# Two expert choices alternate with the next sequence's statistics, and their ranks move behind the next input and output products

## The chip, the cores and the metric

One core of a Trainium2 chip runs the whole program. The metric is the device time of one execution in microseconds, median of several runs. The engines are TensorE (PE), VectorE (DVE), ScalarE (ACT), GpSimd (POOL) and SyncE (SP, which issues DMAs).

## The reference, cut to what matters

The input is 4 sequences of 1024 tokens of 128 values. Three residual stages follow each other, each on a layer norm of the running sum:

```
x = x + 0.5 * ffn(layernorm(x))      # 8 experts, the best 2 of each token, weights by softmax
x = x + lru(layernorm(x))            # linear recurrence with a complex diagonal, along the sequence
x = x + 0.5 * ffn(layernorm(x))      # the same experts again
```

In `ffn`, `logits = x @ router_w.T + router_b`; the two largest are chosen, and each token goes through its two experts (`silu(h1) * h2` between two products). In `lru`, an input product `Bu`, a scan `xs[t] = Lambda * xs[t-1] + Bu[t]`, and an output product `Re(C xs) + D x`.

## The kernel before, in words

The kernel sorts the (token, expert) pairs: each token's row is sent to a place in DRAM that belongs to its expert, and the experts then work through 39 tiles of 256 rows. To know the place, a sequence's choice (`choose`: the two largest logits, as one-hot rows `oh`) is followed on TensorE by `rank` (products with triangles and ones that count the earlier rows of each expert) and on VectorE by `slots` (place from rank, written to `slot_i`). `row_weights` makes the two softmax weights out of the exponential that ScalarE forms from `dif`, the difference of the two largest logits (`exp_dif`).

The change lies in the part between the first and the second expert stage, where the recurrence of sequences g = 0 to 3 runs and the second expert stage's rows are made. Each engine has its order written out by hand, and semaphores tie them.

- VectorE, for each g: `add_recurrence(g)` adds the output products to the residual; `measure` takes the statistics of the next layer norm (8 `bn_stats`, 8 `bn_aggr`); `scales` makes the reciprocal root in ten linked steps, the last of which writes `shift` and releases ScalarE; for g = 1, 2 `row_weights(g-1)` and `slots(g-1)` take turns with `scales`; then `recurrence(g+1)` (the scan), `row_parts(g)` and `choose(g)`. `linked` makes the next step of a chain wait for the last one's end; `together` takes one step of each chain in turn, so that one chain's wait is another's work.
- TensorE, for each g: `bu(g+1)` (input product), `cx(g+1, True)` (the output product's part that comes from the tokens), the transposes of the normalised rows (`transpose_rows`) and `logits(g)`, `cx(g+1, False)` (the part that comes from the states of the scan), `rank(g)`, and the transposes of the recurrence's rows for g+2.
- ScalarE, for each g < 3: `normalise` and `transposed` for the expert rows (copies of the transposes out of PSUM to `xnt`), `high_part`, `normalise` for the recurrence's rows of g+2, `exp_dif(g)`, and then `transposed` for the recurrence's rows of g+2, which `bu(g+2)` reads:

```
normalise(number["lru", 0, g + 2])
exp_dif(1, g)
transposed(number["lru", 0, g + 2])
```

- GpSimd sends the rows of g by 16 indirect DMAs (`send_row`). Sending g begins when `slots(g)` is done; before the 7th it waits for the logits of g+1, before the 13th for the ranks of g+1. It makes 42 sends ahead of the first expert tile's results.

Lines by which to follow: L594 `normalise`, L608 `transposed`, L632 `exp_dif`, L829 and L832 `measure`, L845 to L854 `scales`, L881 to L899 `choose`, L920 to L930 `slots`, L1181 `add_recurrence`, L1350 transposes, L1365 `logits`, L1384 to L1389 `rank`, L1461 `bu`, L1480 and L1484 `cx` from tokens and from states, L1509 the first product of an expert tile, L529 and L546 POOL's sends.

Of the kernel before, what the change touches and what calls it, by code (L numbers as in the profile page):

```python
# [14 lines left out]
BATCH, SEQ = 4, 1024  # L15
TOK = BATCH * SEQ
GT = SEQ // P
# [20 lines left out]
AHEAD_2 = 10  # L38
FIRST_PAUSE, SECOND_PAUSE = 6, 12
APART = 3  # L40
LATE = BATCH - 1
RANKED, LISTED = 5, 10
HALVES = 2 * BATCH
# [17 lines left out]
def macaron_block(nc, x, nu_log, theta_log, b_re, b_im, c_re_t, c_im_t, d_vec, gamma_log,  # L61
                  router_t, router_b, w1_t, b1_t, w2_t, b2, out):
    ctx = ExitStack()
    with ctx:
# [11 lines left out]
        xres = sb("xres", [P, BATCH, GT, P])  # L76
# [4 lines left out]
        bn = sb("bn", [P, GT, 6])  # L81
        mv = sb("mv", [P, 4, GT, 2])
# [220 lines left out]
        order = [("ffn", 0, g) for g in range(BATCH)]  # L303
# [449 lines left out]
        def _(dve):  # L753
# [16 lines left out]
            def together(*chains):  # L770

                chains = list(chains)
                while chains:
                    for chain in list(chains):
                        if next(chain, "ended") == "ended":
                            chains.remove(chain)

            V = nc.vector
# [46 lines left out]
            def measure(n):  # L825

                kind, f, g = order[n]
                for t in range(GT):
                    ins = V.bn_stats(bn[:, t, :], xres[:, g, t, :])  # L829
                link(ins)  # L830
                for t in range(GT):
                    ins = V.bn_aggr(mv[:, n % 4, t, :], bn[:, t, :])  # L832
                link(ins)

            def scales(n, count):

                if n + count > 2:

                    dve.wait_ge(s_xn, 2 * (n + count - 2))
                of = slice(n % 2, n % 2 + count)  # L840
                seen_of = mv[:, n % 4:n % 4 + count, :, :]

                r, r_i = rstd[:, of, :], rstd[:, of, :].bitcast(I32)
                v, minus_half_root, product = [newton[:, i, of, :] for i in range(3)]
                yield from linked(V.tensor_scalar(v, seen_of[:, :, :, 1], EPS, None, ALU.add))  # L845
                yield from linked(V.tensor_scalar(r_i, v.bitcast(I32), -0.5, float(0x5f3759df), ALU.mult, ALU.add))
                yield from linked(V.scalar_tensor_tensor(minus_half_root, v, -0.5, r, ALU.mult, ALU.mult))
                for step in range(3):
                    yield from linked(V.tensor_tensor(product, minus_half_root, r, ALU.mult))
                    ins = V.scalar_tensor_tensor(r, product, 1.5, r, ALU.add, ALU.mult)  # L850
                    if step < 2:
                        ins = V.scalar_tensor_tensor(minus_half_root, product, 1.5, minus_half_root, ALU.add, ALU.mult)
                    yield from linked(ins)
                V.scalar_tensor_tensor(shift[:, of, :], seen_of[:, :, :, 0], -1.0, r, ALU.mult, ALU.mult)\  # L854
                    .then_inc(s_rstd, count)
# [46 lines left out]
            def row_weights(f, g):  # L902
                q = f * BATCH + g
                if (f, g) == (1, LATE):
                    yield from exponential(edif[:, q % 2, :], dif[:, q % 2, :], GT)
                else:

                    dve.wait_ge(s_edif, q + 1)
                yield from linked(V.tensor_scalar(den[:, :], edif[:, q % 2, :], 1.0, 2.0 * WS * WS, ALU.add, ALU.mult))
                yield from linked(V.reciprocal(wk[:, 0, :], den[:, :]))  # L910
                yield from linked(V.tensor_tensor(wk[:, 1, :], wk[:, 0, :], edif[:, q % 2, :], ALU.mult))
                for k in range(TOPK):
                    ins = V.tensor_copy(rows[:, k, g, :, P + 1:P + 2], wk[:, k, :].unsqueeze(2))
                yield from linked(ins)
# [376 lines left out]
            for f in range(2):  # L1291
                if f > 0:
                    for g in range(2):
                        add_outputs(0, g)
                        statistics(number["lru", 0, g])
                    add_outputs(0, 2)
                    measure(number["lru", 0, 2])
                    recurrence(0)
                    add_outputs(0, 3)
                    measure(number["lru", 0, 3])  # L1300
                    for g in range(BATCH):

                        ffn = number["ffn", 1, g]
                        add_recurrence(g)
                        measure(ffn)
                        scale = scales(ffn, 2 if g + 2 < BATCH else 1)
                        if 0 < g < BATCH - 1:
                            together(scale, row_weights(1, g - 1), slots(1, g - 1))
                        else:
                            together(scale)  # L1310
                        if g + 1 < BATCH:
                            recurrence(g + 1)
                        if g < LATE:
                            row_parts(1, g)
                            together(choose(1, g))
                        if g == LATE - 1:
                            together(tile_table(1, LATE), row_weights(1, g), slots(1, g))
                            together(tile_list(1, 1))

                if f > 0:  # L1320
                    late = late_sequence()
                expert_tiles(f, lambda *tile_of: tile(f, *tile_of))
                act_low(NTILE - 1, 1, lambda u: f * NTILE + NTILE - 1 + u)
                for _ in late if f > 0 else tables:
                    pass
# [13 lines left out]
        def _(pe):  # L1339
# [198 lines left out]
            for f in range(2):  # L1538
                b = f * NTILE
                if f > 0:  # L1540
                    lru_matrices()
                    idle_products(48)
                    transpose_rows(number["lru", 0, 0])
                    pe.wait_ge(s_bt, 2)
                    bu(0)
                    transpose_rows(number["lru", 0, 1])
                    pe.wait_ge(s_bt, 3)
                    cx(0, True)
                    cx(0, False)
                    for g in range(BATCH):  # L1550
                        if g + 1 < BATCH:
                            bu(g + 1)
                            cx(g + 1, True)
                        if g < LATE:
                            transpose_rows(number["ffn", 1, g])
                            logits(1, g)
                        if g + 1 < BATCH:
                            cx(g + 1, False)
                        if g < LATE:
                            rank(1, g)  # L1560
                        if g + 2 < BATCH:
                            transpose_rows(number["lru", 0, g + 2])
                    tile_row_of(1)
                    tile_biases(1)
                else:
                    pe.wait_ge(s_w1l, NE)
                    pe.wait_ge(s_picked, 1)
                pe.wait_ge(s_tab, f + 1)
                pe.wait_ge(s_bias, f + 1)

                expert = {0: expert_of(f, 0)}
                for t in range(NTILE + LAG):
                    if t < NTILE:
                        if f > 0 and t == KNOWN:
                            pe.wait_ge(s_bias, 3)
                        pe.wait_ge(s_xt[t % STEP], 16 * sent_before(f, t + STEP))
                    for j in range(HB):
                        if t < NTILE:
                            up(expert[t], f, t, j)
                        if j == 1 and t + 1 < NTILE:  # L1580
                            if f > 0 and t + 1 == KNOWN:
                                pe.wait_ge(s_tab, 3)
                            expert[t + 1] = expert_of(f, t + 1)
                        if t >= LAG:
                            down(expert[t - LAG], t - LAG, j, lambda u: b + t - LAG + u)
                    if f > 0 and t == 0:
                        transpose_rows(number["ffn", 1, LATE])
                    if f > 0 and t == 2:
                        logits(1, LATE)
                    if f > 0 and t == RANKED:  # L1590
                        rank(1, LATE)
                    if f > 0 and t == LISTED:
                        tile_row_of(2)
                    if f > 0 and t == LISTED + 2:
                        tile_biases(2)
# [37 lines left out]
```

## Time and profile before

| | us |
|---|---|
| median of 3 runs (lowest, highest) | 509.63 (508.66, 513.56) |
| the profiled execution, its own time | 510.1 |
| its span, first to last instruction | 508.4 |

The profiled execution took 0.47 us more than the median. Times in the trace count from the start of its span. "Granted clock" is TensorE's: 1.00 is the upper of its two levels (2.4 GHz), 0.50 the lower (1.2 GHz).

### The profile page before, as it was taken

How to read it: one execution, taken by the hardware profiler on the slowest of the kernel's cores; microseconds unless marked ns; L12 is line 12 of the kernel's file. 1: busy time of each engine (PE TensorE's matmuls, PEld its weight loads, DVE VectorE, ACT ScalarE, POOL GpSimd, SP SyncE). 2: the span in 40 equal slices, each digit the busy share in tenths (PEclk: the TensorE clock that was granted, in tenths of full speed). 3: DMA queues.
4: the chain of work that ended last, by engine and by line, in shares of the span. 5: the costliest groups of instructions: out<-in, count | busy, mean ns of one | idle time of the engine just before them, and what ended most of it. 6: DMA issues, size and time to landing. Idle time of an engine off the chain costs nothing.

```text
span 508.4 us, 15697 instructions
## 1 busy us (share of the span) xinstructions
PE 443.3 (87%) x4586; PEld 393.6 (77%) x4586; DVE 427.9 (84%) x1406; ACT 344.2 (68%) x786; POOL 304.4 (60%) x307
## 2 busy tenths in 40 slices
PE   6782599999999999999889893999999999999940
PEld 2772389879999999975888892798888899999940
DVE  8988999889999997769999898589987777777773
ACT  4896179778888888865143641877678888888830
POOL 1077778877777777560001777777677775444470
PEclk9555699999999999999999996799999999999985
DMA  7971444344324433153001223453344343333176
GB/s 259 386 214 52 116 107 101 98 100 90 88 72 93 93 67 67 44 193 146 1 0 54 90 63 91 98 123 72 86 109 107 90 96 81 54 57 64 38 249 248
DMA packets 91662, 54.12 MB, mean 106 GB/s; under 512 B 70924, under 2 KB 81950, under 8 KB 91584
## 3 DMA queue, kind: packets, MB, share of 16 engines
q1 hardware_dynamic: 82496, 36.18, 27.9%
q0 software_dynamic: 9088, 16.94, 11.3%
q8 instruction: 44, 0.72, 0.6%
q14 instruction: 34, 0.28, 0.2%
HBM read 17.25 MB, written 23.24 MB: 80 GB/s over the span
## 4 chain that ended last, share of the span: by engine, by line
PE 52%; DVE 18%; SPq 14%; issue 6%; DMA 6%; ACT 3%; POOL 0%; DVEq 0%; POOLq 0%; ACTq 0%
PE bank L1509 10%; PE bank L1511 9%; PE bank L1510 9%; SPq L440 5%; PE bank L1531 5%; PE bank L1532 5%; PE bank L1533 4%; PE bank L1365 2%; DMA xt_t<-rows 2%; PE bank L1484 2%; SPq L432 2%; SPq L433 2%; PE bank L1480 2%; DVE xres L1143 2%; SPq L444 2%
## 5 line engine op out<-in xcount | busy, mean ns | idle before, releaser
L546 POOL DMA_INDIRECT y<-yout,meta x156 | 164.7, 1056 | 79.7 <-ACT yout L698 37.9
L529 POOL DMA_INDIRECT rows<-rows,slot_i x128 | 137.6, 1075 | 110.9 <-DVE slot_i L930 72.3
L1259 DVE SCALAR_TENSOR_TENSOR wst<-bank,bias,wst 128x256 f32<-128x256 f32 x312 | 149.3, 481 | 45.9 <-ACT wst L680 43.8
L1509 PE MATMUL bank<-xt_t,w1h 128*128 128x256 f16 x624 | 172.1, 276 | 13.1 <-DMA xt_t<-rows 11.5
L680 ACT ACTIVATE wst<-bank,bias 128x256 f32<-128x256 f32 x312 | 145.8, 473 | 52.1 <-PE bank L1511 45.2
L1511 PE MATMUL bank<-xt_t,w1l 128*128 128x256 f16 x624 | 172.0, 276 | 0.0
L1510 PE MATMUL bank<-xt_t,w1h 128*128 128x256 f16 x624 | 172.0, 276 | 0.0
L1531 PE MATMUL bank<-w2h,wst 128*128 x624 | 121.3, 219 | 0.2
L1533 PE MATMUL bank<-w2h,wst 128*128 x624 | 120.0, 219 | 0.0
L1532 PE MATMUL bank<-w2l,wst 128*128 x624 | 120.0, 219 | 0.0
L1265 DVE TENSOR_TENSOR wst<-wst 128x512 f16<-128x512 f32 x156 | 107.8, 691 | 3.7 <-ACT wst L688 3.6
L688 ACT CAST wst<-wst 128x512 f16<-128x512 f32 x156 | 95.3, 611 | 17.0 <-DVE wst L1259 15.3
L1509 PEld LDWEIGHTS bank<-xt_t,w1h 128*128 x624 | 61.7, 99 | 21.2 <-issue 16.3
L1511 PEld LDWEIGHTS bank<-xt_t,w1l 128*128 x624 | 61.7, 99 | 7.9
L1531 PEld LDWEIGHTS bank<-w2h,wst 128*128 128x128 f16 x624 | 60.9, 98 | 6.5 <-issue 2.8
L1510 PEld LDWEIGHTS bank<-xt_t,w1h 128*128 x624 | 61.8, 99 | 4.2
L594 ACT ACTIVATE xn<-xres,shift,rstd 128x128 f32<-128x128 f32 x96 | 38.2, 481 | 38.5 <-DVE shift L854 38.5
L1532 PEld LDWEIGHTS bank<-w2l,wst 128*128 128x128 f16 x624 | 60.9, 98 | 3.1
L1533 PEld LDWEIGHTS bank<-w2h,wst 128*128 128x128 f16 x624 | 61.0, 98 | 0.0
L698 ACT ACTIVATE yout<-bank,meta 128x128 f32<-128x128 f32 x156 | 48.6, 363 | 2.5 <-PE bank L1533 2.3
L1365 PEld LDWEIGHTS bank<-rwt,xnt 128*128 128x128 f32 x128 | 21.7, 263 | 2.2 <-issue 2.1
L1365 PE MATMUL bank<-rwt,xnt 128*128 128x8 f32 x128 | 21.8, 308 | 1.3 <-ACT xnt L608 1.3
(235 smaller groups left out, 483.2 us busy)
## 6 DMA issues: line engine op xcount, KB each, us to landing
rows<-rows SPq DMA_DIRECT2D x16, 256.0 KB, 3.3
yin<-y SPq DMA_DIRECT2D x8, 512.0 KB, 5.7
wst<-in_w_t SPq DMA_DIRECT2D x6, 512.0 KB, 8.3
y<-yout,meta POOLq DMA_INDIRECT x156, 3.0
rows<-padrow SPq DMA_DIRECT2D x18, 130.0 KB
xres<-in_x SPq DMA_DIRECT2D x8, 256.0 KB, 5.1
yin<-in_w_t SPq DMA_DIRECT2D x4, 512.0 KB, 7.1
rows<-rows,slot_i POOLq DMA_INDIRECT x128, 2.3
```

Of the source, the lines that this page charges most:

```text
L529: pool.indirect_dma_start(out=rows_dram[f], out_offset=bass.IndirectOffsetOnAxis(ap=slot_i[:, k, f, g, t:t + 1], axis=0), in_=rows[:, k, g ...
L546: pool.indirect_dma_start(out=y_dram[f], out_offset=bass.IndirectOffsetOnAxis(ap=meta_i[:, t % METAS, r, 0:1], axis=0), in_=yout[:, t % OU ...
L680: nc.scalar.activation(gate[:, j, :], up_bank(f, t, j)[:, 0:SLOT], ACT.Silu, scale=1.0 / WS, bias=bias[:, j, t:t + 1]).then_inc(s_gate[j], 1)
L688: nc.scalar.copy(acth[:, t % BUFS, 2 * half:2 * half + 2, :], act[:, 2 * half:2 * half + 2, :]).then_inc(s_acth[half], 1)
L1259: V.scalar_tensor_tensor(act[:, j, :], up_bank(f, t, j)[:, SLOT:], bias[:, HB + j, t:t + 1], gate[:, j, :], ALU.add, ALU.mult).then_inc(s_ ...
L1265: V.tensor_tensor(actl[:, t % BUFS, h2, :], act[:, h2, :], acth[:, t % BUFS, h2, :], ALU.subtract).then_inc(s_actl[half], 1)
L1509: T.matmul(o, w1h[:, bass.ds(at, P)], xt_t[:, t % STEP, 0, :], start=True, stop=False)
L1510: T.matmul(o, w1h[:, bass.ds(at, P)], xt_t[:, t % STEP, 1, :], start=False, stop=False)
L1511: ins = T.matmul(o, w1l[:, bass.ds(at, P)], xt_t[:, t % STEP, 0, :], start=False, stop=True)
L1531: T.matmul(o, acth[:, t % BUFS, c, rs], w2h[:, bass.ds(at, P)], start=False, stop=False)
L1532: T.matmul(o, acth[:, t % BUFS, c, rs], w2l[:, bass.ds(at, P)], start=False, stop=False)
L1533: ins = T.matmul(o, actl[:, t % BUFS, c, rs], w2h[:, bass.ds(at, P)], start=False, stop=(c == HB - 1 and r == 1))
```

## The change

Two orders are changed, VectorE's and TensorE's; ScalarE's and GpSimd's stay. On VectorE, `choose(0)` and `choose(1)` leave the end of their own round; each alternates, step by step, with the next round's statistics (`measuring`, which is `measure` as a chain). `row_weights` and `slots` join `scales` only after 5 of its steps. `choose(2)` stays where it was. On TensorE `rank(0)` and `rank(1)` leave the end of their round, and come in the next one after `bu` and `cx(…, True)`, ahead of the transposes of the expert rows; `rank(2)` stays.

```diff
+RANK_AFTER = 5
...
+            def measuring(n):
+                kind, f, g = order[n]
+                for t in range(GT):
+                    ins = V.bn_stats(bn[:, t, :], xres[:, g, t, :])
+                    if t < GT - 1:
+                        yield
+                yield from linked(ins)
+                for t in range(GT):
+                    ins = V.bn_aggr(mv[:, n % 4, t, :], bn[:, t, :])
+                    if t < GT - 1:
+                        yield
+                yield from linked(ins)
+
+            def later_by(steps, chain):
+                for _ in range(steps):
+                    yield
+                yield from chain
...
                         add_recurrence(g)
-                        measure(ffn)
+                        if 0 < g < LATE:
+                            together(measuring(ffn), choose(1, g - 1))
+                        else:
+                            together(measuring(ffn))
                         scale = scales(ffn, 2 if g + 2 < BATCH else 1)
-                        if 0 < g < BATCH - 1:
-                            together(scale, row_weights(1, g - 1), slots(1, g - 1))
+                        if 0 < g < LATE:
+                            together(scale, later_by(RANK_AFTER, row_weights(1, g - 1)), later_by(RANK_AFTER, slots(1, g - 1)))
...
                         if g < LATE:
                             row_parts(1, g)
+                        if g == LATE - 1:
                             together(choose(1, g))
-                        if g == LATE - 1:
...
                             bu(g + 1)
                             cx(g + 1, True)
+                        if 0 < g < LATE:
+                            rank(1, g - 1)
                         if g < LATE:
                             transpose_rows(number["ffn", 1, g])
                             logits(1, g)
                         if g + 1 < BATCH:
                             cx(g + 1, False)
-                        if g < LATE:
+                        if g == LATE - 1:
                             rank(1, g)
```

## Rows read from the trace of the kernel before

**Rows 1.** Busy time by engine in the second expert stage; columns as named.

```profile
318.00:484.00 166.00, 163.43 (x1878) 147.24 (x1879) 130.38 (x312) 133.44 (x313) 108.52 (x104) 0.98 0.38 83
```

**Rows 2.** Chain that ended last, between the stages: start us, us, what.

```profile
260.05 0.18 DVE shift L854
...
273.34 3.72 PE bank L1461 x16
277.06 4.46 PE bank L1480 x40
...
288.75 0.20 PE bank L1384
...
317.91 0.39 PE bank L1509
```

**Rows 3.** VectorE's instructions in order of time: start us, us, instruction.

```profile
267.09 0.22 DVE L881 TENSOR_TENSOR lg<-bank,rbb 128x64 f32<-128x64 f32 x1
...
270.17 0.17 DVE L888 TENSOR_TENSOR dif<-m 128x8 f32<-128x8 f32 x1
...
271.02 1.28 DVE L1181 TENSOR_TENSOR xres<-xres,bank 128x512 f32<-128x512 f32 x2
272.33 1.64 DVE L829 BATCH_NORM_STATS2 bn<-xres 128x6 f32<-128x128 f32 x8
...
274.84 0.22 DVE L920 TENSOR_TENSOR slotf<-bank,rev_f 128x64 f32<-128x64 f32 x1
...
277.57 0.17 DVE L854 SCALAR_TENSOR_TENSOR shift<-mv,rstd 128x16 f32<-128x16 f32 x1
...
295.61 0.17 DVE L854 SCALAR_TENSOR_TENSOR shift<-mv,rstd 128x8 f32<-128x8 f32 x1
```

**Rows 4.** VectorE early on, where the first choice alternates with scales.

```profile
18.66 0.22 DVE L881 TENSOR_TENSOR lg<-bank,rbb 128x64 f32<-128x64 f32 x1
18.80 0.16 DVE L845 TENSOR_SCALAR newton<-mv 128x8 f32<-128x8 f32 x1
18.91 0.22 DVE L870 TENSOR_REDUCE m<-lg 128x8 f32<-128x64 f32 x1
```

**Rows 5.** ScalarE in order of time; in brackets idle before it and its releaser.

```profile
270.38 0.21 ACT L632 ACTIVATE edif<-dif 128x8 f32<-128x8 f32 x1 [1.57 <-DVE dif L888]
272.21 1.07 ACT L608 COPY xnt<-bank 128x512 f32<-128x512 f32 x2 [1.62 <-PE bank L1350]
...
306.11 0.21 ACT L632 ACTIVATE edif<-dif 128x8 f32<-128x8 f32 x1 [4.52 <-DVE dif L888]
306.33 1.28 ACT L626 ACT_TABLE_LOAD   x1
```

**Rows 6.** TensorE in order of time.

```profile
266.04 5.38 PE L1484 MATMUL bank<-c_pow,states 128*128 128x128 f32 x32
...
284.56 4.02 PE L1484 MATMUL bank<-c_pow,states 128*128 128x128 f32 x32
...
288.97 0.19 PE L1389 MATMUL bank<-seen,ones 128*128 128x64 f16 x1
...
302.07 5.57 PE L1484 MATMUL bank<-c_pow,states 128*128 128x128 f32 x32
```

**Rows 7.** TensorE in stretches of 2 us: length, busy (instructions), granted clock, DMA.

```profile
264.00:266.00 2.00, 2.00 (x18) 0.90 0.00 0
266.00:268.00 2.00, 2.00 (x10) 0.50 0.03 8
...
322.00:324.00 2.00, 2.00 (x13) 0.59 0.63 137
```

**Rows 8.** GpSimd's sends: 13th row send, last before the tiles, first result.

```profile
291.69 0.96 POOL L529 DMA_INDIRECT rows<-rows,slot_i  x1 [0.30 <-issue]
...
331.39 0.96 POOL L529 DMA_INDIRECT rows<-rows,slot_i  x1 [0.30 <-issue]
333.43 0.99 POOL L546 DMA_INDIRECT y<-yout,meta  x1 [1.08 <-ACT yout L698]
```

## Prediction

> **What bounds the kernel now.** I read the busy time by stages first, then the chain of waits, then each engine's instructions in order of time between the stages. In the second expert stage TensorE is busy 163.4 of 166 us [rows 1]; it runs at its own rate from its first tile at 317.9 [rows 2], so a change between the stages moves the end by as much as it moves that first tile, less at most the 2.6 us of idle there. Between the stages the chain passes from VectorE to ScalarE to TensorE and back, once a sequence [rows 2]. I mark each round by the start of `shift`, the last step of `scales`, which releases ScalarE: 260.05 for g = 0, 277.57 for g = 1, 295.61 for g = 2 [rows 2, 3]. A round takes 17.5 and 18.0 us. What the change does to the time is what it does to the second and third of these marks.
>
> **What it takes away.** `choose` alone on VectorE runs from 267.09 to 271.02, 3.93 us, much of it waiting for its own last step [rows 3]. Where the first choice alternates with another chain, the next step of the choice comes 0.25 us after the last, with the other chain's step inside that time [rows 4]. A `bn_stats` takes 0.205 us (1.64 for 8) [rows 3] and a step of the choice holds the engine 0.14 us [rows 4], so a pair will take about 0.345 us: the 12 linked steps of the choice take 8 x 0.345 + 4 x 0.25 (against the short `bn_aggr`), and `dif` starts 0.1 later, 3.86 us after the statistics begin. Bounds for a pair are 0.25 (all hidden) and 0.46 (nothing hidden); I take the middle because the two pieces are each read from a row. Choice and statistics together then take near 5 us in place of 6.3 (3.93, and 2.4 from the first `bn_stats` at 272.33 to just ahead of 274.84), a saving of 1.3 us a round if VectorE is what the round waits for.
>
> **What it moves, and who waits.** Take g = 1. The order of ScalarE is not changed: `exp_dif(0)` still stands ahead of the copies that give `bu(2)` its tokens. In the rows that `exp_dif` waited 1.57 us for `dif`, and the copies came behind it. At the last one, `exp_dif` waited 4.52 us, and the table load behind it, which needs nothing, began only when it ended [rows 5]. So whatever delays `dif` delays the copies, then `bu(2)`, `cx(2, True)`, and now `rank(0)` behind them. `slots(0)` waits on VectorE for that rank, and behind this wait are queued the rest of `scales` (so ScalarE's `normalise`, TensorE's transposes and logits), `recurrence(2)` and `row_parts(1)`. Nothing else can run there.
>
> The Trainium skill, page "TensorE: Matmul & The Clock Gate", section on the array's architecture, says that ScalarE and VectorE take their queues strictly in order and that TensorE's products stay in program order. The table load's row agrees; by that rule the sum below stands, and if the copies could overtake, the third rival would be the result.
>
> First round, by rows:
> - `cx(1, False)` is the same as before and ends at 266.04 + 5.38 = 271.42 [rows 6]. The second half of `add_recurrence(1)` needs it: 0.05 to release and half of 1.28 [rows 3] gives 272.1. (Before, `choose` filled the time until 271.02, so taking it out here gains only 0.2 us. The moved work was beside TensorE's.)
> - `dif` at 272.1 + 3.86 = 276.0, where it was 270.17.
> - From `dif` to `bu(2)`: 0.21 to `exp_dif`, 0.21 for it, and 1.13 from the first copy (272.21) to the product (273.34) [rows 2, 3, 5], 1.55 in all: 277.5. The transposes will have been ready since 272.
> - `bu(2)` and `cx(2, True)`: from 273.34 to 277.06 + 4.46 = 281.52, about 8.1 us until the next product can start [rows 2]. These ran at the upper clock level. Now TensorE stands idle for over 5 us before them. In the trace its clock fell to the lower level after a stretch of transposes and the 8-column logits (264 to 266), and the next `cx` took 5.38 us where at the upper level it takes 4.02 [rows 6, 7]: 1.36 us lost. After the sparse stretch before the tiles the clock was still low at 322, and back at the upper level by about 323.6: 5.7 us from the first product at 317.91, of which half, 2.85, is lost [rows 2, 7]. I take 2.0, between these two, and 0 and 2.9 as bounds. `rank(0)` then starts at 277.5 + 10.1 = 287.6.
> - `rank` takes 288.75 to 289.16, 0.41 [rows 2, 6], and 0.05 to release: `slots` goes on at 288.1.
> - From there to `shift`: before 2.73 us (274.84 to 277.57) for ten steps [rows 3]; five steps of `scales` are already done, and four remain beside `slots`. I take 1.6, bounds 1.3 and 2.7. `shift` at 289.7, where it was 277.57: 12.1 us late. The 1.3 us saved on VectorE is inside this and gone in the wait, some 9 to 10 us long.
>
> Second round: from `shift` to `cx(2, False)` 266.04 - 260.05 = 5.99 us, as in the round of the trace where TensorE was not held up otherwise [rows 2, 6]; `cx` 5.4 us, since transposes and logits again come before it (bounds 4.0, the upper level, and 6.9, if the low clock lasts 5.7 us); 0.69 for the add, 3.86 to `dif`, 1.55 to `bu(3)`, 10.1 to the rank, 0.46 to `slots`, 1.6 to `shift`. That is 29.65 us in place of 18.04, and puts `shift` at 319.35, where it was 295.61: 23.7 us late.
>
> After that the order is the old one. `cx(3, False)` began 6.46 us after `shift` [rows 3, 6], because TensorE was still at `cx(3, True)`; now it can begin at 5.99, 0.47 sooner. The first tile starts 23.2 us late, at about 341.
>
> GpSimd's queue is moved past too: its 13th send waits for `rank(1)`, which now comes only at the end of the second round, about 1.6 us before the last `shift`. The remaining 30 sends took 40.7 us (291.69 to 332.35), ending 1.1 us before the first result was there [rows 8]. So they will end some 39 us after `shift`, where it was 36.7, about 1.8 us behind the first tile's result (37.8 after `shift` before, 0.5 less now) and not ahead of it. I cost that at nothing, since 8 buffers of results stand between ScalarE and the sends; if they do not cover it, up to 1.9 us. The ranks themselves and the transposes that pass ahead of them cost at most 0.5 us and lie in TensorE's idle time.
>
> Sum: 510.1 + 23.2 = 533.3 us against the profiled execution's own time; that was 0.47 above the median, so **532.8 us** is to be compared with 509.63.
>
> **The rivals.**
> 1. *The clock is not lost.* If TensorE keeps the upper level through the new idle times, 2.0 + 2.0 + 1.4 us fall away: 527.4. For it: `bu` and `cx` are dense. Against it: the fall at 266 came after far less idling [rows 7].
> 2. *The clock stays low longer*, with 2.9 lost before each rank and both later `cx` near 6.9 us, and GpSimd's delay is felt: 532.8 + 1.8 + 1.5 + 1.3 and part of 1.9, about 538.
> 3. *ScalarE's wait does not hold the copies.* Then `bu(2)` starts near 273 and `rank(0)` at 281.4, behind 8.1 us of products; `shift` at 283.5, 6 us late. In the next round `cx` ends 10.0 after `shift`, transposes and copies take 2, products 8.1, rank and slots 2: 22 us in place of 18. Some 9 to 10 us in all: 519. Only a copy that overtakes `exp_dif` would do this; the table load speaks against it [rows 5].
> 4. *The other side: the ranks are there in time*, and VectorE's saved waits are what counts. `slots` asks for them after statistics with choice (5 us) and five steps (1.2 us), that is 6.2 us after 272.1. If the ranks were done by 278.3, both rounds would lose 1.3 us each: 507. It decides at whether `bu(2)` starts by 269.8, which is before `cx(1, False)`, ahead of it on TensorE, has ended [rows 6]. Only if the products took far less than the rows say could it happen. That the steps do not alternate as meant would only delay `dif` and add to the forecast.
>
> **How the numbers follow.** Forecast 0.75; rival 1 0.08, rival 2 0.08, rival 3 0.05, rival 4 0.04. The forecast's own bounds (pair 0.25 or 0.46: 0.8 to 0.9 us a round; steps after the rank: 0.3 less or 1.1 more a round; clock) give 529 to 536. With the first two rivals the range is 526 to 538. About 1% is what a measurement of this kernel can tell from no change. Slower by over 1%: forecast and rivals 1 to 3, 0.93 after some doubt in the chain; within 1%: rival 4, 0.04; faster by more, for which I find no mechanism, 0.03.
>
> **What would show it.** In the trace after: VectorE idle for 9 to 10 us ahead of `slotf` L920, twice, released by L1389; ScalarE idle ahead of `exp_dif` L632 for 6 us or more; L1461 of g = 2 starting near 277.5, with a granted clock of 0.50; L854 at about 289.7 and 319.3; the first L1509 near 341; GpSimd idle before its 13th send, near 10 us. I am wrong if L920 runs without a wait, if L608 for the recurrence's rows starts before L632, or if the second expert stage gives back more than 2.6 us.

## The result, and the profile after

The changed kernel takes 537.14 us (median of 4 runs, 536.27 to 538.36) where the kernel before, run beside it, takes 510.99: 1.050 times as long, with an interval of 1.045 to 1.055. The forecast was 532.8, range 526 to 538; as a difference to the kernel before it was 23.2 us, and 26.2 were measured. The profiled execution of after has a span of 536.1 us, 27.7 more than before's 508.4. Later ratios are each against the kernel before on the same chip; executions in a second, slower state are left out of them, so that a ratio need not be the quotient of the two medians beside it.

Line numbers move with the change: `shift` is now L875, `slotf` L941, `dif` L909, `add_recurrence` L1202, `exp_dif` L633, the copies L609, `bu` L1485, `cx` L1504 (tokens) and L1508 (states), `logits` L1389, the last product of `rank` L1413, the tiles' first product L1533, POOL's sends L530 and L547.

VectorE in order of time, in brackets its idle time ahead of the instruction and what ended it:

```profile
276.51 0.17 DVE L909 TENSOR_TENSOR dif<-m 128x8 f32<-128x8 f32 x1
...
288.08 0.22 DVE L941 TENSOR_TENSOR slotf<-bank,rev_f 128x64 f32<-128x64 f32 x1 [9.13 <-PE bank L1413]
...
289.51 0.16 DVE L875 SCALAR_TENSOR_TENSOR shift<-mv,rstd 128x16 f32<-128x16 f32 x1
...
319.25 0.23 DVE L941 TENSOR_TENSOR slotf<-bank,rev_f 128x64 f32<-128x64 f32 x1 [8.98 <-PE bank L1413]
...
320.66 0.28 DVE L875 SCALAR_TENSOR_TENSOR shift<-mv,rstd 128x8 f32<-128x8 f32 x1
```

The two waits of 9 us are most of the change: in [rows 3] `slotf` ran without one. ScalarE shows the gate behind them. It sits idle until `dif`, and the copies for `bu` follow the exponential at once, where in [rows 5] they came 1.8 us later, after transposes:

```profile
276.71 0.21 ACT L633 ACTIVATE edif<-dif 128x8 f32<-128x8 f32 x1 [8.83 <-DVE dif L909]
276.83 1.05 ACT L609 COPY xnt<-bank 128x512 f32<-128x512 f32 x2
289.71 3.19 ACT L595 ACTIVATE xn<-xres,shift,rstd 128x128 f32<-128x128 f32 x8 [11.84 <-DVE shift L875]
```

TensorE, then its granted clock in stretches of 2 us:

```profile
265.24 6.77 PE L1508 MATMUL bank<-c_pow,states 128*128 128x128 f32 x32
...
277.93 5.41 PE L1485 MATMUL bank<-xnt,bt_pow 128*128 128x256 f32 x16 [5.05 <-ACT xnt L609]
283.18 4.63 PE L1504 MATMUL bank<-k_lag,xnt 128*128 128x128 f32 x40
...
293.86 3.42 PE L1389 MATMUL bank<-rwt,xnt 128*128 128x8 f32 x16
297.14 6.24 PE L1508 MATMUL bank<-c_pow,states 128*128 128x128 f32 x32
...
328.42 6.00 PE L1508 MATMUL bank<-c_pow,states 128*128 128x128 f32 x32
...
344.59 0.39 PE L1533 MATMUL bank<-xt_t,w1h 128*128 128x256 f16 x1 [4.09 <-DMA xt_t<-rows]
```

```profile
276.00:278.00 2.00, 0.07 (x1) 1.00 0.00 0
278.00:280.00 2.00, 2.00 (x6) 0.55 0.02 4
...
292.00:294.00 2.00, 1.19 (x7) 0.50 0.10 33
...
300.00:302.00 2.00, 2.00 (x12) 0.50 0.39 120
```

`bu` comes after 5 us without work, and starts at the lower level (1.2 GHz): 5.41 us, where the chain of before shows 3.72 [rows 2]. TensorE's second gap, 3.4 us until ScalarE's `normalise`, is followed by transposes and logits at the lower level too, and most of `cx` from states behind them runs there as well: 6.24 us for 4.02 [rows 6]. The Trainium skill, page "TensorE: Matmul & The Clock Gate", section "HAM oscillation — how this bites in real kernels", tells that kernels whose products come in bursts with gaps pay for the slower clock at each burst; this trace agrees, with 5.41 for 3.72 at the first.

The span's 27.7 us by marks: the first `shift` is 0.9 us earlier (259.12 for 260.05; work ahead of the change, not an effect of it); round 1 takes 30.39 us for 17.52 (+12.9), round 2 31.15 for 18.04 (+13.1); from the last `shift` to the first tile 23.93 for 22.30 (+1.6); from there to the end 191.5 for 190.5 (+1.0). Nothing is given back in the expert stage, which is as full as before [rows 1]:

```profile
344.00:512.00 168.00, 164.76 (x1895) 148.49 (x1896) 131.43 (x316) 134.21 (x315) 111.69 (x106) 0.98 0.38 84
```

GpSimd's pause before its 13th send, and the first tile's results behind the 42nd:

```profile
304.54 0.96 POOL L530 DMA_INDIRECT rows<-rows,slot_i  x1 [0.30 <-issue]
320.02 0.95 POOL L530 DMA_INDIRECT rows<-rows,slot_i  x1 [14.52 <-PE bank L1413]
...
359.75 0.99 POOL L547 DMA_INDIRECT y<-yout,meta  x1 [1.07 <-ACT yout L699]
```

It waits 14.5 us for `rank(1)`, and still it is GpSimd that waits 1.07 us for the first result, as in [rows 8].

### The profile page after: what moved, and what is told of

Same layout as the page of the kernel before. It is cut to its first block, busy times and chain, and to the rows that moved or that the text cites. A ratio compares the mean times of both kernels' runs of the same rounds, so it can differ in the third digit from the quotient of the medians.

```text
span 536.1 us, 15697 instructions
## 1 busy us (share of the span) xinstructions
PE 455.6 (85%) x4586; PEld 404.5 (75%) x4586; DVE 425.0 (79%) x1406; ACT 342.9 (64%) x786; POOL 309.0 (58%) x307
## 4 chain that ended last, share of the span: by engine, by line
PE 47%; DVE 13%; SPq 11%; POOL 9%; issue 9%; DMA 8%; ACT 3%; POOLq 0%; DVEq 0%; ACTq 0%
PE bank L1533 8%; PE bank L1535 8%; PE bank L1534 8%; POOL rows L530 7%; PE bank L1555 4%; PE bank L1556 4%; PE bank L1557 4%; PE bank L1508 3%; SPq L441 3%; POOL y L547 2%; PE bank L1485 2%; DMA rows<-rows 2%; PE bank L1389 2%; DMA xt_t<-rows 2%; ACT xn L595 2%
## 5 line engine op out<-in xcount | busy, mean ns | idle before, releaser
L530 POOL DMA_INDIRECT rows<-rows,slot_i x128 | 138.6, 1083 | 138.4 <-DVE slot_i L951 85.5
L547 POOL DMA_INDIRECT y<-yout,meta x156 | 168.4, 1079 | 75.7 <-ACT yout L699 32.3
L1533 PE MATMUL bank<-xt_t,w1h 128*128 128x256 f16 x624 | 172.7, 277 | 11.7 <-DMA xt_t<-rows 11.2
L1533 PEld LDWEIGHTS bank<-xt_t,w1h 128*128 x624 | 61.9, 99 | 19.9 <-issue 14.8
L1374 PE MATMUL bank<-ident,xn 128*128 128x128 f32 x96 | 19.1, 344 | 13.7 <-ACT xn L595 13.7
L1485 PE MATMUL bank<-xnt,bt_pow 128*128 128x256 f32 x64 | 17.9, 442 | 10.9 <-ACT xnt L609 10.9
```

The costliest lines, as they stand in the source:

```text
L530: pool.indirect_dma_start(out=rows_dram[f], out_offset=bass.IndirectOffsetOnAxis(ap=slot_i[:, k, f, g, t:t + 1], axis=0), in_=rows[:, k, g ...
L547: pool.indirect_dma_start(out=y_dram[f], out_offset=bass.IndirectOffsetOnAxis(ap=meta_i[:, t % METAS, r, 0:1], axis=0), in_=yout[:, t % OU ...
L1533: T.matmul(o, w1h[:, bass.ds(at, P)], xt_t[:, t % STEP, 0, :], start=True, stop=False)
```

## The experiments

The theory to test is that of two gates: the ranks stand behind `bu` and `cx`, and these stand, by way of ScalarE's order, behind `dif`, which the change also makes late. The rivals: one of the two alone, or the clock alone. Since the work ahead of the change ends at different times in different traces, marks are given from each trace's first `shift`.

| kernel | ratio to before (interval) | round 1, us | round 2, us | first tile after first `shift`, us |
|---|---|---|---|---|
| before | 1 | 17.5 | 18.0 | 57.9 |
| the change | 1.050 (1.045 to 1.055) | 30.4 | 31.2 | 85.5 |
| pe_only | 1.033 (1.026 to 1.039) | 24.2 | 26.3 | 74.4 |
| dve_only | 1.026 (1.019 to 1.034) | 21.2 | 26.8 | 75.9 |
| act_order | 1.028 (1.022 to 1.034) | 24.5 | 24.8 | 73.7 |
| rank_first | 1.019 (1.014 to 1.024) | 19.8 | 24.0 | 70.0 |
| mid_act | 1.005 (1.001 to 1.009) | 18.3 | 19.8 | 59.2 |
| late_serial | 1.017 (1.011 to 1.022) | 19.8 | 19.6 | 63.5 |
| after_fill | 1.033 (1.027 to 1.039) | 27.3 | 27.3 | 75.8 |
| before_fill | 1.000 (0.996 to 1.004) | 17.5 | 18.2 | 56.9 |
| before_tr | 1.002 (0.999 to 1.005) | 18.9 | 18.3 | 59.5 |

### pe_only: the ranks moved, the choice not

The kernel before, with the change's edit to TensorE alone:

```diff
                             cx(g + 1, True)
+                        if 0 < g < LATE:
+                            rank(1, g - 1)
...
-                        if g < LATE:
+                        if g == LATE - 1:
                             rank(1, g)
```

> VectorE's order of before (the choice at the end of its own round), TensorE's order of the change (ranks behind bu and cx from tokens). Two-gate theory: what costs is the ranks' place behind bu and cx (8 to 10 us of products); with dif early again bu(2) starts near 273.5 as before, but slots still wait for the rank until 281 to 283, some 6 us in each of the two rounds, and the clock sags a little less. Sum 11 to 18 us over the kernel before: 521 to 528. Rival, late choice alone: the ranks' place costs little once dif is early, 510 to 513. Rival, clock alone: TensorE's idle time before bu is gone, so its losses of some 7 us in all stay away and little is left: 512 to 516.

Measured: 528.21 us against 512.96. VectorE in the two rounds:

```profile
281.56 0.23 DVE L920 TENSOR_TENSOR slotf<-bank,rev_f 128x64 f32<-128x64 f32 x1 [6.61 <-PE bank L1389]
...
308.07 0.22 DVE L920 TENSOR_TENSOR slotf<-bank,rev_f 128x64 f32<-128x64 f32 x1 [6.75 <-PE bank L1389]
```

`bu(2)` starts 13.0 us after the first `shift`, as before (13.3), at the upper clock level (3.72 us), and still `slots` waits 6.6 us for the ranks behind the products. Behind that wait TensorE idles 4.7 us for the expert rows, and then the logits take 3.42 us and `cx` from states 6.04 and 6.49 behind the two waits, so the price of the wait has a loss of clock in it. The ranks' place alone costs over half of the change; the rival that it costs little falls, and so does the clock as the only cause.

### dve_only: the choice moved, the ranks not

The change, with TensorE's order of before.

> VectorE's order of the change (choice beside the next statistics), TensorE's order of before (rank at the end of its round, ahead of the transposes of the recurrence's rows). Two-gate theory: slots find their rank in time (VectorE idles under 1 us there), but dif comes 6 us later, so exp_dif, the copies and bu(2) do (start near 278.5 for 273.3), and TensorE's own chain of bu, cx, transposes, logits, cx becomes the bound: 9 to 17 us over the kernel before, 519 to 527. Rival, ranks' place alone: with the ranks back in their place the cost is gone, 508 to 512 (1 us a round of choice no longer hidden under cx at most).

Measured: 527.77 us against 512.96. `slotf` has no wait. What waits instead, as a summary of who waited for whom between 255 and 320 (total, times, longest):

```profile
PE bank L1408 <- DVE oh L910: 9.8, 2, 4.9
```

```profile
DVE wst L1178 <- PE bank L1485: 11.1, 2, 5.7
```

TensorE stands idle for the choice, with the transposes of the recurrence's rows behind the rank; and the scan (L1178) waits for `bu`. It is not ScalarE's gate that holds `bu` here, though that was expected: the exponential has ended at 276.1, and the copies start at 277.56, when the transposes are there. In TensorE's old order a late choice holds `bu` by way of the rank. So the choice's place, too, costs half of the change by itself, though in the change it holds `bu` by ScalarE's order. The rival "ranks' place alone" falls.

### act_order and rank_first: one gate taken off

act_order puts the exponential behind the copies; rank_first puts the ranks ahead of `bu`:

```diff
-                        exp_dif(1, g)
                         if g + 2 < BATCH:
                             transposed(number["lru", 0, g + 2])
+                        exp_dif(1, g)
```

```diff
+                        if 0 < g < LATE:
+                            rank(1, g - 1)
                         if g + 1 < BATCH:
                             bu(g + 1)
                             cx(g + 1, True)
-                        if 0 < g < LATE:
-                            rank(1, g - 1)
```

> The change, with ScalarE's exp_dif put behind the copies of the recurrence's rows. Two-gate theory: one gate is gone: bu(2) starts near 273 in place of 277.9, without 5 us of idle TensorE before it, the rank ends near 282, VectorE waits some 4 us ahead of slotf in place of 9, in both rounds; 7 to 10 us less than the change: 527 to 530. Rival, the copies are not held by exp_dif but by something else (transposes, PSUM): 536 to 538, as the change.

> The change, with the ranks ahead of bu(g+1) and cx from tokens in their new round. Two-gate theory: VectorE's wait ahead of slotf falls from 9 us to under 0.5, shift of round 1 near 279.5 in place of 289.5; bu(2) still starts near 277.5 to 278 behind exp_dif, so TensorE's chain stays late: 516 to 524. Rival, the wait is not the ranks' place (they are late for another reason): above 530.

Measured: 527.44 and 523.06 us against 512.96. In act_order the copies end 3 us ahead of the exponential, and VectorE waits 3.2 us in place of 9:

```profile
275.75 1.07 ACT L609 COPY xnt<-bank 128x512 f32<-128x512 f32 x2 [4.69 <-PE bank L1374]
279.93 0.21 ACT L633 ACTIVATE edif<-dif 128x8 f32<-128x8 f32 x1 [3.11 <-DVE dif L909]
```

```profile
285.33 0.23 DVE L941 TENSOR_TENSOR slotf<-bank,rev_f 128x64 f32<-128x64 f32 x1 [3.16 <-PE bank L1413]
```

The Trainium skill's statement that ScalarE takes its queue strictly in order ("TensorE: Matmul & The Clock Gate", section on the array's architecture) is what this run shows from both sides: the copies wait where they stand behind, and do not where they stand ahead. In rank_first VectorE's wait for the rank is gone, but TensorE waits 4.0 us for `oh` with `bu` behind it, and the scan 4.2 us for `bu`. What ends the wait of `bu` is the copies, 0.6 us after the rank, and they stand behind the exponential: ScalarE's gate is the one left on. `bu` then takes 6.60 us for 3.72.

```profile
PE bank L1408 <- DVE oh L910: 8.0, 2, 4.0
```

```profile
DVE wst L1178 <- PE bank L1485: 8.3, 2, 4.2
```

```profile
276.08 6.60 PE L1485 MATMUL bank<-xnt,bt_pow 128*128 128x256 f32 x16 [0.61 <-ACT xnt L609]
```

Each gate off gives back 2 to 3 per cent, and neither alone all of it.

### mid_act and late_serial: both gates off

mid_act is the change with act_order's edit, and `rank(1, g - 1)` between `bu(g + 1)` and `cx(g + 1, True)`. late_serial is mid_act without the taking of turns:

```diff
-                            together(measuring(ffn), choose(1, g - 1))
+                            measure(ffn)
+                            together(choose(1, g - 1))
```

> The change with both gates mended: exp_dif behind the copies, and the ranks between bu and cx from tokens. VectorE's order is the change's. Two-gate theory: bu(2) starts near 273 again, the rank ends within 1 us of the choice, VectorE idles under 1 us ahead of slotf; what stays is that the choice, before hidden beside cx from states, now stands in the path from the add to shift, some 1.5 us a round, and a clock loss of 0 to 4 us: 1 to 7 us over the kernel before, 511 to 518. Rival, alternating is a gain once the ranks come in time (the fourth rival of the prediction): 1.3 us a round under the kernel before, 507 to 509.

> As mid_act (both gates mended), but the statistics first and the choice behind them, step by step without taking turns. If the alternating itself saves what the prediction took (6.3 us for the two in a row against 5), this is 1.3 us a round slower than mid_act, 2.6 in all plus up to 2 of clock: 515 to 519 where before is 512, 1.010 of it. If the alternating is hidden behind TensorE's products anyway: as mid_act, 512 to 515.

Measured: mid_act 514.48 us against 512.65, late_serial 518.36 against 512.36. The two gates hold nearly all of the loss. What is left, mid_act's half per cent, lies, as far as the marks show it, in the choice's new place. Between the add and `shift` of round 1, mid_act:

```profile
273.35 0.69 DVE L1202 TENSOR_TENSOR xres<-xres,bank 128x512 f32<-128x512 f32 x1 [1.22 <-PE bank L1508]
...
277.83 0.17 DVE L909 TENSOR_TENSOR dif<-m 128x8 f32<-128x8 f32 x1
...
281.61 0.17 DVE L875 SCALAR_TENSOR_TENSOR shift<-mv,rstd 128x16 f32<-128x16 f32 x1
```

From the start of the add's second half to that of `shift` is 8.26 us; in late_serial it is 9.73 (269.87 to 279.60):

```profile
269.87 0.69 DVE L1202 TENSOR_TENSOR xres<-xres,bank 128x512 f32<-128x512 f32 x1 [1.22 <-PE bank L1509]
...
279.60 0.17 DVE L875 SCALAR_TENSOR_TENSOR shift<-mv,rstd 128x16 f32<-128x16 f32 x1
```

So taking turns saves 1.5 us in round 1 against doing both in a row (1.4 in round 2, 8.25 for 9.65), near the 1.3 of the prediction. It is not all that parts the two runs: late_serial's first tile comes 4.3 us later by the marks, of which 2.5 us lie in its last `cx` from states, 6.57 us for 4.07, at the lower clock level. But in before the choice was not in this path at all: the add and all behind it took from 271.66 to 277.57, 5.9 us (271.02 and half of 1.28) [rows 3], the choice lying beside `cx` from states. The saving is one on a cost that the change first brings onto the path. That mid_act's half per cent is this cost is argued and not shown: some 2.4 us a round are more than the 1.3 us by which its first tile moves, its three `cx` from states took 1.2 us less in all than in before (13.7 for 15.0), and no run has the choice alone in its old place.

### after_fill and before_fill: the clock

after_fill is the change with products of ones by ones in its gaps (20 after the transposes of the recurrence's rows, 2 or 7 ahead of the expert rows' transposes, 3 between their halves); before_fill is the kernel before with such products ahead of the first expert transposes and around both lists of tiles:

```diff
+            def fill(count, slots_read):
+                wait(pe, s_slot, slots_read)
+                for _ in range(count):
+                    T.matmul(rank_ps[:, :], ones16[:, :], ones16[:, :].unsqueeze(1).to_broadcast([P, 4, P]), start=True, stop=True)
```

> The change with idle products of TensorE (512 columns, into the ranks' bank when its ranks have been read) in its new gaps: 20 after the transposes of the recurrence's rows, 2 or 7 ahead of the expert rows' transposes and 3 between their halves. No work is left out. Theory, gates plus clock: the granted clock stays at 1.00 through most of 272 to 335, the two later cx from states take 4.1 in place of 6.1 us, the logits 1.9 for 3.4, bu 3.7 for 5.3; 7 to 11 us less than the change: 526 to 530; VectorE's wait ahead of slotf shrinks only to 8 us. Rival, the clock is the whole of it: near the kernel before, 512 to 516. Rival, the clock is not worth anything here: 536 to 538.

> The kernel before with idle products where its own clock falls: 2 and 3 around the first expert transposes between the stages, and 4 to 15 around each stage's list of tiles, ahead of the first tile. If the lower clock at the start of the two expert stages costs half of the 5.7 us after 317.9 (and the same after 57.5) and 1.4 us of the first cx from states, up to 7 us come back: 504 to 508 where before is 511. If the idle products arrive too late or hold the tiles up: 510 to 513.

Measured: after_fill 529.94 us against 512.65, 1.7 per cent less than the change; before_fill 511.37 against 512.65, no difference. In after_fill `bu` (3.72 us) and the logits (1.92) are back at the upper level, and VectorE's waits shrink only to 7.4 and 7.5 us: the clock is a part, and not the cause. But `cx` from states was mended only in part (5.57 and 5.58 us for 6.24 and 6.00, where 4.1 was expected): the clock still fell after the logits (here L1391, `cx` is L1517).

```profile
293.07 1.92 PE L1391 MATMUL bank<-rwt,xnt 128*128 128x8 f32 x16
294.97 5.57 PE L1517 MATMUL bank<-c_pow,states 128*128 128x128 f32 x32
```

```profile
294.00:296.00 2.00, 2.00 (x14) 0.76 0.24 75
296.00:298.00 2.00, 2.00 (x11) 0.50 0.26 74
```

In before_fill the second expert stage starts at the upper level and 1.0 us sooner after the first `shift`, and the time shows no gain. ScalarE normalises the last sequence first, and the gates of the first tile, with VectorE behind them, wait for that:

```profile
316.74 3.19 ACT L594 ACTIVATE xn<-xres,shift,rstd 128x128 f32<-128x128 f32 x8 [5.19 <-DVE shift L854]
319.83 1.17 ACT L680 ACTIVATE wst<-bank,bias 128x256 f32<-128x256 f32 x3
```

```profile
320.43 1.27 DVE L1259 SCALAR_TENSOR_TENSOR wst<-bank,bias,wst 128x256 f32<-128x256 f32 x3 [3.77 <-ACT wst L680]
```

In before VectorE waits the same 3.77 us there, and goes on 62.7 us after the first `shift`, in before_fill 62.2 us after it. The slow first tile of before is mostly hidden behind ScalarE: of the 1.0 us, 0.5 is left at this point, less than these runs can tell.

### before_tr: a try at a faster kernel

The kernel before, with the transposes of the recurrence's rows ahead of the rank:

```diff
-                        if g < LATE:
-                            rank(1, g)
                         if g + 2 < BATCH:
                             transpose_rows(number["lru", 0, g + 2])
+                        if g < LATE:
+                            rank(1, g)
```

> The kernel before with the transposes of the recurrence's rows ahead of the rank, so that bu of the next round does not stand behind the choice by way of TensorE. By the rows the rank waits 0.2 us for the choice and takes 0.4, and exp_dif is done ahead of the copies: 0.4 to 0.8 us a round: 510 to 512 where before is 512. Rival: the transposes are not on the path at all, or ScalarE's wait for dif takes over: no change.

Measured: 512.6 us against 512.36, no difference that the interval shows; a gain of over 0.7 us lies outside it. In its trace `bu` starts 1.66 and 1.65 us after the end of `cx` from states, where before it took 1.92 and 2.27 [rows 2, 6, and 290.85 in round 2], so the transposes were on the path for 0.3 and 0.6 us; but `cx` itself took 6.63 and 5.54 us, for 5.38 and 4.02, at the lower clock, which outweighs it in this execution. None of the runs points to a kernel that beats before.

## Why the prediction was right, and where it was short

- *Who waits for whom*: right. VectorE ahead of `slotf` 9.13 and 8.98 us (9 to 10 foretold); ScalarE ahead of `exp_dif` 8.83 and 9.37 (6 or more); `bu(2)` at 277.93 (277.5), at a granted clock of 0.55 (0.50); `shift` at 289.51 and 320.66 (289.7 and 319.3). That the whole needs both gates is shown by the runs: the ranks' gate alone is on in pe_only (1.033) and act_order (1.028), ScalarE's alone in rank_first (1.019), and with both off mid_act costs half a per cent.
- *Choice beside the statistics*: 3.78 us from the add's end to `dif` (3.86 foretold); 1.42 from `dif` to `bu` (1.55); 1.43 from `slotf` to `shift` (1.6).
- *The clock, term by term*: too small by some 4 us, which, less the 0.9 us by which the first `shift` was early, is why the first tile came at 344.6 and not at 341. `bu` with `cx` from tokens lost 1.7 and 1.5 us and not 2.0. But the logits behind the new gaps also ran at the lower level, 3.42 us; I had taken the distance from `shift` to `cx` from a round with logits of 2.13. `cx` from states began 7.63 and 7.76 us after `shift`, not 5.99, and took 6.24 and 6.00, not 5.4. In round 1, where nothing had changed ahead of it, it took 6.77 for 5.38.
- *After the last `shift`*: wrong in sign. I foretold 0.47 us less; it is 1.6 more, by those logits and that `cx`.
- *GpSimd*: I foretold that its sends would end 1.8 us behind the first result. They end 1.07 ahead of it, for the tiles were later and the sends quicker (38.7 us for 30, 40.7 before). Its pause was 14.5 us and not 10. No cost, as taken.
- *The rivals*: the first, that the clock is not lost, fell with the 5.41 us of `bu`. The second, with 538, is the nearest to the 537.1 measured, but its terms are not what came: `cx` from states lay between the forecast's 5.4 and its 6.9, the loss before the ranks was below the forecast's and not above it, and GpSimd's delay was not felt. The slow logits stand in neither sum; that `bu` was priced 0.3 and 0.5 us too high took a part of them back, which is luck. The third (no hold by ScalarE) is what act_order builds: it foretold 519, some 9.4 us over before, and the run gave 14.5; the clock's losses, which it left out, stayed (logits 3.42 us, `cx` from states 6.38, 5.64 and 6.69). The fourth (ranks in time, 507) is what mid_act builds: 1.005 of before and not 0.995. It failed at its price: it counted the saved waits of the choice as a gain, though the forecast's own first step had the choice beside TensorE's work.
- The 1.0 us in the tail behind the first tile is within the spread: in the traces of all the kernels, which have the same tiles there, the tail takes from 189.6 to 193.9 us.

## What to carry to other kernels

Before a serial chain is put beside other work to fill its waits, look whether it was in the path at all: here it lay beside a product, and its new place was the path. When a step is moved later on one engine, follow what stands behind its readers on the other engines' queues; a tiny exponential in front of a copy turned 6 us of delay into idle TensorE. And price an idle TensorE with everything that comes after it until its clock is back, small products too, not only the next big one.

## What the runs showed of the hardware that was not expected

The same code ahead of the change gave `cx` from states of the first round 5.38 us in before, 6.77 in after, 6.63 in before_tr and 4.09 in mid_act and late_serial (in mid_act TensorE idled less just before it, in late_serial as long as in before): whether the clock falls after the logits, and for how long, differs between executions, which puts near 2.7 us of luck on a single trace. With idle products ahead of and between the transposes it stayed up through the logits (1.92 us) and no longer: in all four places where they stood (three in after_fill, one in before_fill) it was at 0.50 within the `cx` behind them, while the 20 ahead of `bu` kept it at 1.00.
